# Products of two pairs made in one VectorE operation, and one rounded part taken later

**Trace summary.** The page is one execution under the profiler, slowest core; times in us unless marked ns, Lnnn a source line. Parts: engine busy times, 40 slices in busy tenths (PEclk is TensorE's granted clock), DMA queues, the critical chain, the costliest instruction groups (busy, mean ns, idle before and its releaser), DMA issues.

```text
span 1978.6 us, 28691 instructions
## 1 busy us (share of the span) xinstructions
PE 1954.2 (99%) x7222; PEld 1354.8 (68%) x7222; DVE 1907.5 (96%) x1040; ACT 1835.9 (93%) x3668; POOL 1776.7 (90%) x954
## 2 busy tenths in 40 slices
PE   7999999999999999999999999999999999999999
PEld 3577677677676776676776676676676776776764
DVE  5999999999999999999999999999999999999993
ACT  4999999999999999999999999999999999999983
POOL 3799999999999999999999999999999999999952
PEclk9999999999999999999999999999999999999999
DMA  7544544544544544544544544545545545445420
GB/s 253 187 180 172 202 178 172 207 176 173 206 176 174 205 176 175 206 174 177 204 173 178 200 172 175 199 172 186 188 179 189 185 173 194 183 170 203 178 107 0
DMA packets 103106, 355.08 MB, mean 179 GB/s; under 512 B 23537, under 2 KB 64529, under 8 KB 78898
## 3 DMA queue, kind: packets, MB, share of 16 engines
q1 hardware_dynamic: 93842, 344.90, 46.6%
q0 software_dynamic: 8192, 8.40, 1.6%
q10 hardware_dynamic: 1056, 1.59, 0.2%
HBM read 313.25 MB, written 16.78 MB: 167 GB/s over the span
## 4 chain that ended last, share of the span: by engine, by line
DVE 28%; POOL 23%; issue 22%; PE 13%; DMA 11%; ACT 2%; DVEq 1%; POOLq 0%; SPq 0%; ACTq 0%
POOL low L368 15%; PE acc L665 11%; DMA front<-x_twice 10%; DVE cut L555 10%; DVE whole L555 9%; POOL gath L355 5%; DVE low L588 5%; DVE low_one L588 4%; POOL low_one L368 2%; DVE feats L594 1%; POOL squares_low L376 1%; ACT high L786 1%; PE h_b L752 1%; PE h_a L752 1%; DMA cut<-x_twice 0%
## 5 line engine op out<-in xcount | busy, mean ns | idle before, releaser
L368 POOL TENSOR_TENSOR low<-cut,high 128x1024 fp32r<-128x1024 f32 x504 | 1197.3, 2407 | 88.9 <-ACT high L786 57.1
L786 ACT ACTIVATE high<-cut 128x2048 fp32r<-128x2048 f32 x378 | 711.9, 1919 | 25.9 <-PE acc L665 10.0
L665 PE MATMUL acc<-whole,w_sb 128*128 128x512 f32 x1260 | 571.1, 592 | 0.0
L665 PE MATMUL acc<-high,w_high 128*128 128x512 f32 x1512 | 499.0, 411 | 7.7 <-ACT h_a L821 6.3
L665 PE MATMUL acc<-high,w_low 128*128 128x512 f32 x1512 | 468.7, 391 | 0.0
L355 POOL DMA_INDIRECT gath<-in_tables,rows_sb x256 | 380.0, 1485 | 69.9 <-issue 62.4
L665 PE MATMUL acc<-low,w_high 128*128 128x512 f32 x1512 | 432.6, 408 | 2.1 <-POOL low L368 2.0
L665 PEld LDWEIGHTS acc<-whole,w_sb 128*128 128x128 f32 x1260 | 238.0, 189 | 226.2 <-issue 211.2
L665 PEld LDWEIGHTS acc<-high,w_high 128*128 128x128 f32 x1512 | 280.7, 188 | 108.4 <-issue 42.6
L665 PEld LDWEIGHTS acc<-low,w_high 128*128 128x128 f32 x1512 | 283.8, 188 | 90.7 <-issue 21.3
L665 PEld LDWEIGHTS acc<-high,w_low 128*128 128x128 f32 x1512 | 283.8, 188 | 63.0
(11 more groups left out here) (67 smaller groups left out, 1774.8 us busy)
## 6 DMA issues: line engine op xcount, KB each, us to landing
front<-x_twice SPq DMA_DIRECT2D x126, 1024.0 KB, 5.5
back<-x_twice SPq DMA_DIRECT2D x63, 2048.0 KB, 7.4
x<-x_twice SPq DMA_DIRECT2D x63, 512.0 KB, 3.7
x_twice<-gath SPq DMA_DIRECT2D x126, 128.0 KB, 1.7
squares_parts<-squares_high SPq DMA_DIRECT2D x504, 32.0 KB, 3.4
squares_parts<-squares_low SPq DMA_DIRECT2D x252, 32.0 KB, 1.8
gath<-in_tables,rows_sb POOLq DMA_INDIRECT x256, 3.4
front<-x_twice SPq DMA_DIRECT2D x4, 512.0 KB, 6.9
```

The source lines that it names most:

```text
L368: op = pool.tensor_tensor(l[:, e, :], made(c, unit)[:, e, :], h[:, e, :].bitcast(f32), ALU.subtract)
L665: last = pe.matmul(acc[:, cols], w, x[:, cols], start=start, stop=stop)
L786: act.activation(h[:, 0:n, :], made(c, unit)[:, 0:n, :], ACT.Copy).then_inc(high_made, 1)
```

**Timings so far.**

| of the profiled execution | |
|---|---|
| its own time | 1980.44 us |
| its span | 1978.6 us |
| PE (TensorE) busy | 1954.2 us, 99% |
| DVE (VectorE) busy | 1907.5 us, 96% |
| ACT (ScalarE) busy | 1835.9 us, 93% |
| POOL (GpSimd) busy | 1776.7 us, 90% |
| granted TensorE clock | 0.998 |
| from 120 to 1880 us (1760 us): PE, DVE, ACT, POOL busy | 1753.7, 1750.6, 1690.8, 1661.5 us |
| DVE product of 128x2048 (L555), of 128x1024 (L577, first chunk), mean | 2.28, 1.22 us |
| DVE sums (L594), 58 of them, mean | 1.01 us |
| ACT rounding of 128x2048 (L786), mean | 1.92 us |
| POOL subtraction of 128x1024 (L368), mean | 2.41 us |

**Reference program.**

```python
e = jnp.stack([tbl_0[ids[:, 0]], ..., tbl_31[ids[:, 31]]], axis=1)
...
x0 = inputs
h = inputs
for i in range(n_layers):                       # 2 layers
    z = jnp.einsum('bhd,bmd->bhmd', h, x0).reshape(batch, H * M, dim)
    out = jnp.einsum('bcd,oc->bod', z, Ws[i]) + bs[i][None, :, None]
    out = jax.nn.relu(out)
    if i != n_layers - 1:
        h = out[:, :size // 2, :]               # 64 rows go on
        finals.append(out[:, size // 2:, :])
    else:
        finals.append(out)
result = jnp.sum(jnp.concatenate(finals, axis=1), axis=-1)
...
h = jnp.concatenate([z, dense_ctx], axis=1)
h = jnp.maximum(h @ W_top1 + b_top1, 0.0)
h = jnp.maximum(h @ W_top2 + b_top2, 0.0)
y = h @ W_top3
```

**Modification.** VectorE makes b0 and b1 in one operation of 128 x 4096, with b0's and b1's waits ahead of it and two counts at its end, and a0 and a1 likewise; in the last two chunks, which have none two ahead of them, b0 and b1 stay apart. The ring slots become parts of one tensor so that two units lie side by side. TensorE takes the rounded part of a0 after that of b2 (before: ahead of it), and ScalarE makes the rounded part of a0 after the first eight sums of layer 0 (before: ahead of them).

```diff
--- before.py
+++ after.py
@@ -80,8 +80,10 @@
         x4 = sb("x4", [128, COLS])
         front = [sb(f"front{p}", [128, FRONT, COLS]) for p in range(2)]
         back = sb("back", [128, BACK, COLS])
-        whole = [sb(f"whole{r}", [128, PAIR, COLS]) for r in range(RING_WHOLE)]
-        cut = [sb(f"cut{r}", [128, PAIR, COLS]) for r in range(RING_CUT)]
+        whole_all = sb("whole", [128, RING_WHOLE * PAIR, COLS])
+        cut_all = sb("cut", [128, RING_CUT * PAIR, COLS])
+        whole = [whole_all[:, r * PAIR:(r + 1) * PAIR, :] for r in range(RING_WHOLE)]
+        cut = [cut_all[:, r * PAIR:(r + 1) * PAIR, :] for r in range(RING_CUT)]
         high = [sb(f"high{r}", [128, PAIR, COLS], f32r) for r in range(HIGHS)]
         low = [sb(f"low{r}", [128, PAIR, COLS], f32r) for r in range(LOWS)]
         high_one = [sb(f"high_one{r}", [128, 1, COLS], f32r) for r in range(HIGH_ONES)]
@@ -248,10 +250,18 @@
                 return w1_sb[:, WHOLE.index((unit, e)), :]
             return w1_stage[:, CUT.index((unit, e)), :]
 
+        def slot(c, unit):
+            if SPLIT.get(unit) == PAIR:
+                return place(cut_units, RING_CUT, c, unit)[0]
+            return place(whole_units, RING_WHOLE, c, unit)[0]
+
         def made(c, unit):
-            if SPLIT.get(unit) == PAIR:
-                return cut[place(cut_units, RING_CUT, c, unit)[0]]
-            return whole[place(whole_units, RING_WHOLE, c, unit)[0]]
+            return (cut if SPLIT.get(unit) == PAIR else whole)[slot(c, unit)]
+
+        def made_together(c, units):
+            lo, n = slot(c, units[0]) * PAIR, len(units) * PAIR
+            assert [slot(c, u) for u in units] == [slot(c, units[0]) + i for i in range(len(units))]
+            return (cut_all if SPLIT.get(units[0]) == PAIR else whole_all)[:, lo:lo + n, :]
 
         def high_of(c, unit):
             if SPLIT[unit] == PAIR:
@@ -517,9 +527,8 @@
 
         @block.vector
         def _(dve):
-            def product(c, unit):
+            def product_waits(c, unit):
                 p = c[1]
-                kind, j = unit
                 if unit == ("l0", 0):
                     if is_lifted(c):
                         dve.wait_ge(lifted, number(c) - (LIFTED - 1))
@@ -546,13 +555,19 @@
                         dve.wait_ge(unit_used, count(order, c, last[1], last[0]))
                     else:
                         dve.wait_ge(first_used, len(FIRST))
+
+            def product(c, *units):
+                kind, j = units[0]
+                n = len(units) * PAIR
+                for unit in units:
+                    product_waits(c, unit)
                 x = h_b if kind == "b" else h_a if kind == "a" or is_lifted(c) else x4
-                a = x[:, :].rearrange("p (a n) -> p a n", a=1).to_broadcast([128, PAIR, COLS])
+                a = x[:, :].rearrange("p (a n) -> p a n", a=1).to_broadcast([128, n, COLS])
                 if j * PAIR < FRONT:
-                    b = front[p][:, j * PAIR:(j + 1) * PAIR, :]
+                    b = front[c[1]][:, j * PAIR:j * PAIR + n, :]
                 else:
-                    b = back[:, j * PAIR - FRONT:(j + 1) * PAIR - FRONT, :]
-                dve.tensor_tensor(made(c, unit)[:, :, :], a, b, ALU.mult).then_inc(unit_made, 1)
+                    b = back[:, j * PAIR - FRONT:j * PAIR - FRONT + n, :]
+                dve.tensor_tensor(made_together(c, units), a, b, ALU.mult).then_inc(unit_made, len(units))
 
             def first_product(h, unit):
                 kind, j = unit
@@ -618,12 +633,14 @@
             low_part((1, 0), ("l0", 0))
 
             def step(c):
-                product(c, ("b", 0))
-                product(c, ("b", 1))
+                if exists(ahead(c)):
+                    product(c, ("b", 0), ("b", 1))
+                else:
+                    product(c, ("b", 0))
+                    product(c, ("b", 1))
                 sums1(before(c))
                 product(c, ("b", 2))
-                product(c, ("a", 0))
-                product(c, ("a", 1))
+                product(c, ("a", 0), ("a", 1))
                 product(c, ("a", 2))
                 product(c, ("a", 3))
                 product(c, ("b", 3))
@@ -712,8 +729,8 @@
                     low_use((1, 0), ("l0", 1), acc0, stop=True)
                 high_use(c, ("b", 1), acc1)
                 low_use(c, ("b", 0), acc1)
+                high_use(c, ("b", 2), acc1)
                 high_use(c, ("a", 0), acc1)
-                high_use(c, ("b", 2), acc1)
                 low_use(c, ("b", 1), acc1)
                 high_use(c, ("a", 1), acc1)
                 whole_use(c, ("b", 3))
@@ -884,9 +901,9 @@
                 if exists(ahead(c)):
                     square(ahead(c))
                 high_part(c, ("b", 2))
-                high_part(c, ("a", 0))
                 if exists(after(c)):
                     sums0(after(c), 0, CHUNK // 2)
+                high_part(c, ("a", 0))
                 high_part(c, ("a", 1))
                 high_part(c, ("a", 2))
                 if exists(ahead(c)):
```

**Forecast.** A ring of engines over two chunks sets the pace: VectorE 28.55, ScalarE 1.9, GpSimd 29.0, handovers about 0.3, together 59.8 us, 29.9 per chunk against 29.83. Over about 61 chunks 4 to 5 us more: 1985 us (1973 to 1998).

**Effect.** Run time went up by 3.2%.

The changed kernel took 2042.8 us (median of 4 runs, 2040.03 to 2047.85) against 1979.99 us before (4 runs): the ratio is 1.0319, 95% interval 1.0305 to 1.0333. It is 3.2% slower.

The account below looks back on a forecast made before the run.

Parts of the forecast that it names:

- the loss comes from handing over b0 late: VectorE hands b0 over with b1, 2.2 us later, delaying ScalarE and GpSimd; 4 to 5 us more in all.
- ScalarE and GpSimd would start 0.7 us later for it: ScalarE's b0 rounding and GpSimd's first subtraction, which hangs on it, each begin 0.7 us later than before.
- The ring and its length: VectorE, ScalarE's b0, GpSimd's list, back to VectorE's next b2: 59.8 us over two chunks, 29.9 per chunk against 29.83.
- each merge saves 0.08 us of VectorE, 0.17 us per chunk: On VectorE, each merged pair saves about 0.08 us by one operation start less, about 0.17 us per chunk.
- a0's later rounded part costs nothing: The later a0 only gives ScalarE sums to do meanwhile; its rounded part comes just before TensorE wants it.
- The other side, 1969 us: GpSimd catches up, the long third chunk disappears, every chunk takes 29.65 us, ending near 1969 us; chance of faster 0.27.

**Why the prediction missed.**

The forecast was 1985 us, slower by 4 to 5 us; it came out 2042.8, slower by 63 us.

The main cause is that b0 is handed over 2.3 us later, together with b1, on a lap of three engines (VectorE, ScalarE, GpSimd) that had less slack than that: 1.3 us, the lap's 28.3 us against the 29.65 of a short chunk before. VectorE's b0 goes to ScalarE for rounding, then to GpSimd, whose remainders of b0, b1 and b2 free the buffer slot that VectorE's second l0 product needs; after that product and four remainder steps VectorE makes the next b0. With two unchanged operations in the old buffers, and only b0's count held back until b1, the kernel took 2021.2 us, 42 us more than before; with b0 and b1 in one operation and everything else as before, save the buffers side by side, 2028.6 us; with the whole change but b0 and b1 apart, 1998.1 us. With the change every chunk that waits for no transfer takes 30.65 us, which is the sum of that lap's durations.

Point by point:

- **That the loss comes from handing over b0 late** was right for most of the loss, and so was that ScalarE and GpSimd would start 0.7 us later for it: in a chunk of the new trace ScalarE starts b0 4.46 us after VectorE does, in one of the old trace 3.74. ScalarE now sits idle 1.36 us and GpSimd 0.84 us for it in that chunk.
- **The ring and its length: this is the step that failed.** I followed the late b0 through all of GpSimd's list to the slot of the next chunk's b2, and got a lap of 59.8 us over two chunks, 29.9 us per chunk. That wait exists (0.28 us ahead of b2 in one chunk of the trace), but a shorter way back was overlooked: the slot that GpSimd frees with b2's remainder, in the middle of its list, is the one l0's second product needs in the same chunk. That lap is 28.3 us without b1 and 30.65 us with it, both sums of durations in the traces; the overlooked lap costs 0.8 us more per chunk than the mean pace before (29.87), over ten times what I had put down (0.07).
- **That each merge saves 0.08 us of VectorE, 0.17 us per chunk,** was slightly too much for the a pair and of the wrong sign for the b pair. From start to next start the wide a operation takes 4.33 us against 4.40 for two. The wide b operation takes 4.35 against 4.40, but it also waits for the last reader of b1's slot, VectorE's own operation just ahead of it, and starts 0.18 us later: 0.13 us more per chunk in all. The Trainium skill, page "VectorE: DVE Perf Modes", section "Rules for kernel authors", says of chained VectorE operations not to fuse them for performance, and to minimize their number, not the semaphores. The trace agrees with the first, as one operation less saved 0.05 us. By the second alone b0 and b1 would be one operation; here the later count that comes with it cost 42 us, and the measurement decides.
- **The transfers of front were left out.** These DMAs refill what a0 and a1 have read and start when these are counted as made. Counted together, a0 and a1 start both transfers 0.8 us apart instead of 2.2; the second then takes 7.8 us to land instead of 5.7, and VectorE waits for it in some chunks (24.4 us in 18 waits). With only a0's count held back in the kernel before (and its rounded part late) it took 1998.3 us against 1980.2; with a0 and a1 in one operation and b0 and b1 apart, 1998.1. So this part costs some 18 us by itself. It adds less to the b part (2042.8 - 2028.6 = 14 us), as the wait for front partly takes the place of the wait for GpSimd ahead of the same product, l0's second, which in the trace shows either one or the other.
- **That a0's later rounded part costs nothing** was right: with that alone the kernel took 1979.85 against 1980.22 us.
- **The other side, 1969 us,** assumed that GpSimd would wait less. It waits more for ScalarE: 58.0 us in 57 waits, where it was 12.3 us in 20.

**What to carry to other kernels.**

One operation instead of two is also one announcement instead of two: the first half is handed over later by the length of the second. Before merging, follow the first half through every engine to every buffer it frees, not only to the end of the list, and add up each lap that comes back to the merged operation; where a lap has less slack than the delay, the loss comes in every turn. Waits of the merged parts are merged too, so look which of them is for the operation just ahead, and which transfers start from the counts.

**What the hardware showed.**

The fixed cost of a VectorE operation is nearly hidden when the next one need not wait: operations of 128 x 2048 started 2.20 us apart while each was shown as 2.28 us long, and joining two of them shortened the pair only from 4.40 to 4.35 us. Where the operation had to wait for the one just ahead, the overlap of 0.08 us became a gap of 0.10 us.

Two transfers of 1 MB issued 0.8 us apart instead of 2.2: the median from issue to landing of the second rose from 5.7 to 7.8 us, of the first from 4.8 to 4.9.
